# Cross attention's beginning: order and queues of the loads, staging of the weights, place of the first projection

## The chip, the cores and the metric

One core of one Trainium2 chip runs the whole kernel in one launch. The metric is the time of one execution on the device in microseconds (us); the kernel before takes 2432.62 us (median of three runs).

## The reference

x has 64 sequences of 32 tokens and 512 features; a context of 64 x 257 x 512 belongs to it. All is float32. Three blocks follow each other, each with a residual; the change is in the first:

```
xn   = layernorm(x)                                    # no gain, no bias
Sim  = xn@w1 [rows] + ctx@w2 [columns] + (xn*w3)@ctx^T + b_sim
A    = softmax(Sim, over the 257 context rows)
hq   = A @ ctx
Batt = softmax(max(Sim, over the context), over the 32 tokens)
bar  = Batt @ xn                                       # one row a sequence
x1   = x + concat(xn, hq, xn*hq, xn*bar) @ W_qv + b_qv # W_qv is 2048 x 512
x2   = x1 + linear attention and mixture of experts(layernorm(x1))
out  = x2 + top-k feed-forward(layernorm(x2))
```

## The kernel before, in words

`cross_attention` (from L113) works on 16 tiles of 128 tokens, four sequences each. SyncE, TensorE, ScalarE and VectorE each have an instruction stream of their own, written out by hand; semaphores tie them. There is no planner: the order in the source is the order on the engine. Tiles 0, 1, 14 and 15 are written out; tiles 2 to 13 run in a hardware loop over pairs (`in_pairs`, L276, and the loop at L261 on SyncE), with register addresses (`bass.ds`).

A tile's work: VectorE normalises (`norm`), TensorE transposes it into `ps_t` (L306), ScalarE copies to `hcT` (L385), VectorE makes the weighted copy `sim_w` (`weigh`, L467), TensorE multiplies with the transposed context `ctxT` (`similarities`, L316: 32 small products), VectorE takes the maximum (`highest`, L488), ScalarE the exponential `probs` (L381). TensorE transposes that (L328), ScalarE copies it to `probsT` (L397), and TensorE multiplies with the plain context `ctxN` (L339: the pooled rows, `ps_hq`; its end counts `hq_ps`). VectorE adds the 257th context row, `ctxR` (L512, L529), which gives `hq`; TensorE transposes it into `ps_hqt` (L347). The attention over tokens gives `bar` by way of `batt` and `barT` (L352, L417, L357, L421).

The projection with W_qv is `project(t, par, q)` for the four quarters q of the 2048 features. Each float32 factor is split into a rounded high part and a rest (`split_hi` on ScalarE L376, `split_lo` on VectorE L455), and `three_products` (L83 to L85) multiplies high by high, high by low and low by high: twelve products of 512 columns a quarter. Quarter 0 of tile t comes right behind its pooled rows; quarters 1 to 3 come in the next tile's turn, around the transposes of its `probs` and ahead of its pooled rows. In tile 0 W_qv itself has to be split: `r_hi` on ScalarE (L411, four instructions of 128x2048), `r_lo` on VectorE (L537). The raw quarters stand in the second buffers of `ctxT` and `ctxN`, so that tile 1's context is loaded only when the quarters that stand there are split (`wq_split`).

The layernorm's statistics of x (`statistics`, L443 and L445) come four tiles at a time: tiles 0 to 3 first of all, 4 to 7 at the end of W's splitting, 8 to 11 and 12 to 15 in tile 1, around `finish` (L473, the residual) and ahead of `hq`. The square root is taken twice on ScalarE (`deviations`, L370): tiles 0 to 3, then tiles 4 to 15 at the end of tile 1.

SyncE issues all loads on one queue: four tiles of x, the six constants (L223 to L228), context of tile 0 (`ctxT`, `ctxN`, four DMAs of `ctxR`), W's quarters (L245), x, then behind waits the context of tile 1 and x; from tile 2 on, the context of tile t is issued when `hq_ps` and `hq_done` of tile t - 2 have come (L231, L234, L238).

```
sp.wait_ge(wq_split, QUARTERS // 2)
load_ctxT(1, 1)
load_x(2)
sp.wait_ge(wq_split, QUARTERS)
load_ctxN(1, 1)
```

Of the kernel before, what the change touches and what calls it, by code (L numbers as in the profile page):

```python
# [17 lines left out]
F32 = mybir.dt.float32  # L18
# [3 lines left out]
ALU = mybir.AluOpType  # L22
# [90 lines left out]
def cross_attention(nc, dram, keep):  # L113
    with ExitStack() as stack:
# [41 lines left out]
        x1_mean_var = fr.sbuf("x1_mean_var", [P, 2])  # L156
# [11 lines left out]
        wq_in = [fr.sem(f"wq_in{q}") for q in range(4)]  # L168
# [44 lines left out]
        halves = [ctxT[1][:].rearrange("p c b j -> p (c b j)"), ctxN[1].rearrange("p b c d -> p (b c d)")]  # L213
        wq_raw = [halves[q // 2][:, q % 2 * DC * D:(q % 2 + 1) * DC * D].rearrange("p (k n) -> p k n", n=D) for q in range(QUARTERS)]
# [5 lines left out]
        def _(sp):  # L220
            sp.dma_start(x[:, 0:TILES_PER_GROUP, :],
                         dram["x"][0:GROUP, :].rearrange("(t p) d -> p t d", p=P)).then_inc(x_in[0], 16)
            sp.dma_start(ident[:], dram["ident"]).then_inc(small_in, 16)  # L223
            sp.dma_start(w_sim[:], dram["w_sim"]).then_inc(small_in, 16)
            sp.dma_start(b_sim[:], dram["b_sim"].partition_broadcast(P)).then_inc(small_in, 16)
            sp.dma_start(seq_of[:], dram["seq_of"]).then_inc(small_in, 16)
            sp.dma_start(b_qv[:], dram["b_qv"].partition_broadcast(P)).then_inc(small_in, 16)
            sp.dma_start(w1_row[:], dram["w1_row"].partition_broadcast(P)).then_inc(small_in, 16)  # L228

            def load_ctxT(t, par):  # L230
                sp.dma_start(ctxT[par][:], dram["ctxT"][bass.ds(t, 1)].rearrange("o p c b j -> p (o c) b j")).then_inc(ctxT_in[par], 16)  # L231

            def load_ctxN(t, par):
                sp.dma_start(ctxN[par], dram["ctxN"][bass.ds(t, 1)].rearrange("o p b c d -> p (o b) c d")).then_inc(ctxN_in[par], 16)  # L234

            def load_ctxR(t, par):
                for b in range(PER_TILE):
                    sp.dma_start(ctxR[par][b * SEQ:(b + 1) * SEQ, :],  # L238
                                 dram["ctxR"][bass.ds(t, 1), b].rearrange("o d -> (o d)").partition_broadcast(SEQ)).then_inc(ctxR_in[par], 16)

            load_ctxT(0, 0)
# [5 lines left out]
            def load_x(g):  # L247
                rows = slice(g * GROUP, (g + 1) * GROUP)
                sp.dma_start(x[:, g * TILES_PER_GROUP:(g + 1) * TILES_PER_GROUP, :],
                             dram["x"][rows, :].rearrange("(t p) d -> p t d", p=P)).then_inc(x_in[g], 16)  # L250
# [25 lines left out]
        def in_pairs(eng, tile):  # L276

            tile(0, 0, True, False)
            tile(1, 1, False, False)
            with eng.Fori(1, TILES // 2 - 1) as pair:  # L280
                tile(2 * pair, 0, False, False)
                tile(2 * pair + 1, 1, False, False)
            tile(TILES - 2, 0, False, False)
            tile(TILES - 1, 1, False, True)

        def is_second(t):
            return isinstance(t, int) and t == 1

        @block.tensor
        def _(pe):  # L290
            pe.wait_ge(small_in, 16 * 6)

            def project(t, par, q, first=False):

                pe.wait_ge(split_done, QUARTERS * t + q + 1)
                if first:
                    pe.wait_ge(wq_split, QUARTERS if q else 1)
# [25 lines left out]
            def tile(t, par, first, last_tile):  # L323
                if not first:
                    project(t - 1, 1 - par, 1)
# [4 lines left out]
                if not first:  # L330
                    project(t - 1, 1 - par, 2)
                    project(t - 1, 1 - par, 3)
# [11 lines left out]
                project(t, par, 0, first)  # L344
# [22 lines left out]
        def _(act):  # L367
# [1848 lines left out]
```

## Time and profile before

| | |
|---|---|
| runs | 2426.97, 2432.62, 2435.11 us |
| the profiled execution's own time | 2431.92 us |
| its span | 2430.2 us, 34,845 instructions |
| TensorE busy | 2346.5 us (97%) |
| VectorE busy | 1633.0 us (67%) |
| ScalarE busy | 1134.6 us (47%) |
| mean granted clock of TensorE | 0.986 |

Times are counted from the span's start. PE is TensorE, PEld its weight loads, DVE VectorE, ACT ScalarE, SPq SyncE's queue; L is a line of the kernel before. In a timeline a row has the start, the duration, engine, line, operation, output <- inputs and count; a bracket gives the engine's idle time just before and who released it. In a table of stretches each engine has its busy us and its number of instructions, in the order PE, PEld, DVE, ACT, POOL.

### The profile page before, as it was taken

Reading aid. Unit: us, or ns where it says so; the run is one execution under the profiler, and the core shown is the slowest. Engines: PE = TensorE matmul, PEld = TensorE weight load, DVE = VectorE, ACT = ScalarE, POOL = GpSimd, SP = SyncE. Lnnn points to the kernel's source line nnn. Section 1 sums busy time; section 2 is a strip of 40 time slices with the busy share of each in tenths; the row PEclk is TensorE's granted clock in tenths of the full one; section 3 lists DMA queues with packets and bytes.
Section 4 is the critical chain, followed back from the end, with each engine's and each line's share of the span. In section 5 each row is a group of like instructions: output and inputs, shape, how many; then the busy total and the mean of one; then the engine's idle time right before and its main releaser. Section 6 shows DMA issues by size and latency. Waiting matters only on the chain.

```text
span 2430.2 us, 34845 instructions
## 1 busy us (share of the span) xinstructions
PE 2346.5 (97%) x13344; PEld 1930.9 (79%) x13344; DVE 1633.0 (67%) x2645; ACT 1134.6 (47%) x1697; POOL 3.7 (0%) x5
## 2 busy tenths in 40 slices
PE   5999969999979999999999999999999999999999
PEld 3667668999968888888888888888888888777777
DVE  6766567787786657556575786575666757857763
ACT  3433253454464535354544555453545445544452
POOL 0000000000000000000000000000000000000000
PEclk8999989999988999999999999999999999999999
DMA  9766420000012111111111111111121111111211
GB/s 370 292 260 260 178 77 10 10 18 11 27 63 83 57 48 61 62 53 65 44 61 48 61 48 54 51 49 52 44 65 44 61 48 61 48 36 61 78 36 43
DMA packets 49249, 188.38 MB, mean 78 GB/s; under 512 B 7248, under 2 KB 7504, under 8 KB 45008
## 3 DMA queue, kind: packets, MB, share of 16 engines
q1 hardware_dynamic: 49104, 186.36, 21.7%
q8 instruction: 101, 1.65, 0.3%
q14 instruction: 44, 0.36, 0.0%
HBM read 177.95 MB, written 8.39 MB: 77 GB/s over the span
## 4 chain that ended last, share of the span: by engine, by line
PE 66%; DVE 3%; ACT 1%; issue 1%; ACTq 0%; DVEq 0%
PE ff_ps_down L83 11%; PE ff_ps_down L85 11%; PE ff_ps_down L84 11%; PE ff_ps_up L83 10%; PE ff_ps_up L85 10%; PE ff_ps_up L84 10%; PE ff_ps_lead L1491 1%; PE ff_ps_up L1521 1%; PE ff_ps_lead L1500 0%; DVE ff_stats L1853 0%; PE ff_ps_lead L1483 0%; DVE x_res L2010 0%; ACT ff_stage L1741 0%; DVE x_res L2012 0%; DVE ff_up_lo L1842 0%
## 5 line engine op out<-in xcount | busy, mean ns | idle before, releaser
L83 PE MATMUL ff_ps_up<-r_hi,ff_up_hi 128*128 128x512 f32 x1120 | 450.2, 402 | 3.6 <-DVE ff_up_lo L1842 2.0
L85 PE MATMUL ff_ps_up<-r_hi,ff_up_lo 128*128 128x512 f32 x1120 | 438.4, 391 | 0.0
L84 PE MATMUL ff_ps_up<-r_lo,ff_up_hi 128*128 128x512 f32 x1120 | 437.9, 391 | 0.0
L83 PE MATMUL ff_ps_down<-ff_down_hi,ff_hid_hi 128*128 128x512 f32 x864 | 340.2, 394 | 2.0 <-DVE x_res L2017 2.0
L85 PE MATMUL ff_ps_down<-ff_down_hi,ff_hid_lo 128*128 128x512 f32 x864 | 336.6, 390 | 0.0
L84 PE MATMUL ff_ps_down<-ff_down_lo,ff_hid_hi 128*128 128x512 f32 x864 | 336.3, 389 | 0.0
L2017 DVE SCALAR_TENSOR_TENSOR x_res<-ff_ps_down,moe_share,x_res 128x512 f32<-128x512 f32 x256 | 191.7, 749 | 186.4 <-PE ff_ps_down L85 183.7
L1998 DVE TENSOR_TENSOR ff_hid_lo<-ff_stage,ff_hid_hi 128x512 fp32r<-128x512 f32 x320 | 220.6, 689 | 142.6 <-ACT ff_stage L1741 140.0
L83 PEld LDWEIGHTS ff_ps_up<-r_hi,ff_up_hi 128*128 128x128 f32 x1120 | 212.1, 189 | 48.3 <-ACT ff_stage L1721 2.9
L85 PEld LDWEIGHTS ff_ps_up<-r_hi,ff_up_lo 128*128 128x128 f32 x1120 | 211.3, 189 | 44.9
L84 PEld LDWEIGHTS ff_ps_up<-r_lo,ff_up_hi 128*128 128x128 f32 x1120 | 211.8, 189 | 42.8
L1721 ACT ACTIVATE ff_stage<-ff_ps_up 128x512 f32<-128x512 f32 x80 | 46.9, 587 | 412.1 <-PE ff_ps_up L85 412.1
L1740 ACT ACTIVATE ff_hid_hi<-ff_stage,ff_up_bias 128x512 fp32r<-128x512 f32 x240 | 173.9, 725 | 127.7 <-DVE ff_stage L1977 70.6
L83 PEld LDWEIGHTS ff_ps_down<-ff_down_hi,ff_hid_hi 128*128 128x128 f32 x864 | 162.4, 188 | 35.8 <-DVE x_res L2017 3.0
L85 PEld LDWEIGHTS ff_ps_down<-ff_down_hi,ff_hid_lo 128*128 128x128 f32 x864 | 162.2, 188 | 34.2
L84 PEld LDWEIGHTS ff_ps_down<-ff_down_lo,ff_hid_hi 128*128 128x128 f32 x864 | 162.3, 188 | 33.4
L1741 ACT ACTIVATE ff_stage<-ff_stage,ff_up_bias 128x512 f32<-128x512 f32 x240 | 170.6, 711 | 0.0
L83 PE MATMUL ff_ps_down<-r_hi,ff_hid_hi 128*128 128x512 f32 x416 | 163.7, 393 | 0.0
L85 PE MATMUL ff_ps_down<-r_hi,ff_hid_lo 128*128 128x512 f32 x416 | 162.1, 390 | 0.0
L84 PE MATMUL ff_ps_down<-r_lo,ff_hid_hi 128*128 128x512 f32 x416 | 161.9, 389 | 0.0
L1656 ACT ACTIVATE ff_up_hi<-ff_sums 128x1024 fp32r<-128x1024 f32 x80 | 84.4, 1055 | 137.3 <-DVE ff_sums L1832 137.3
L1977 DVE TENSOR_TENSOR ff_stage<-ff_ps_up,ff_stage 128x512 f32<-128x512 f32 x80 | 55.0, 687 | 111.2 <-PE ff_ps_up L85 96.2
(292 smaller groups left out, 4207.1 us busy)
## 6 DMA issues: line engine op xcount, KB each, us to landing
passing<-up_w SPq DMA_DIRECT2D x80, 512.0 KB, 3.4
passing<-down_w SPq DMA_DIRECT2D x80, 512.0 KB, 3.4
xa_ctxT<-ctxT SPq DMA_DIRECT2D x16, 2056.0 KB, 8.2
passing<-ctxN SPq DMA_DIRECT2D x8, 2048.0 KB, 13.5
xa_ctxN<-ctxN SPq DMA_DIRECT2D x8, 2048.0 KB, 13.3
passing<-attn_w SPq DMA_DIRECT2D x5, 1024.0 KB, 5.7
x_res<-x SPq DMA_DIRECT2D x4, 1024.0 KB, 11.2
xa_ctxR<-ctxR SPq DMA_DIRECT2D x64, 64.0 KB, 11.3
```

Source lines behind the costliest of these rows:

```text
L83: pe.matmul(out, w_hi, m_hi, start=first, stop=False, skip_group_check=resumed)
L84: pe.matmul(out, w_hi, m_lo, start=False, stop=False, skip_group_check=resumed)
L85: return pe.matmul(out, w_lo, m_hi, start=False, stop=last, skip_group_check=resumed)
L1491: mm = pe.matmul(ps_lead[:, 0:logits], h_raw[:, DC * g + c, t * P:(t + 1) * P], w[:, c, :], start=c == 0, stop=c == DC - 1)
L1521: return pe.matmul(bank[:], shut[:, at:at + 1].to_broadcast([P, P]), left_outT[half][:], start=first, stop=True, skip_group_check=bank is ...
L1656: act.activation(up_hi[q % 2][:, 3:7], weight_sums, copy).then_inc(s["up_sum_hi"], 1)
L1721: act.activation(stage[0], chain_bank(q)[:], copy).then_inc(s["copied"], 1)
L1740: act.activation(hid_hi[:, g, f, :], src, func, bias=bias)
L1741: act.activation(stage[at], src, func, bias=bias).then_inc(s["hid_hi_done"], 1)
L1977: dve.tensor_tensor(stage[0], ps_2[:], stage[0], ALU.add).then_inc(s["added"], 1)
L1998: dve.tensor_tensor(hid_lo[:, g, f, :], stage[at], hid_hi[:, g, f, :].bitcast(F32), ALU.subtract).then_inc(s["hid_done"], 1)
L2017: a = dve.scalar_tensor_tensor(row, ps_down[t % 3][:], share[:, tile, e:e + 1], row, ALU.mult, ALU.add)
```

## The change

The edits, all in `cross_attention`:

- SyncE loads x of tile 0 alone first, then `ctxT` of tile 0, x of tiles 1 to 3, `ctxN` and `ctxR` of tile 0, W's quarters 0 and 1, `ctxT` of tile 1, quarters 2 and 3 (each when the quarter two before it is split), `ctxN` and `ctxR` of tile 1. It then waits for those two to land. The other x loads come four tiles at a time behind the context of tiles 2, 3 and 4.
- The six constants are issued on ScalarE's queue.
- W's quarters have two staging buffers of their own (`w_raw`), and are split one at a time: 0 ahead of `weigh(1)`, 1 behind the first product of features, 2 and 3 at the end of tile 0. Their high parts are likewise spread in ScalarE's order.
- In tile 0 quarter 0 of the projection comes behind the pooled attention (`barT`), and the similarities of tile 1 behind it. The maximum and the exponential of tile 1 move to the end of tile 0.
- Statistics: tile 0 alone, tiles 1 to 3 ahead of `highest(0)`, 4 to 7 in tile 2, then one tile each in tiles 3 to 10. Square roots: tile 0, tiles 1 to 3, then at the end of tiles 2, 6 and 10.
- The tile loops of all engines are written out, with constant addresses. The statistics of x1 go straight to their place, without a copy, with a wait on `x1_aggr_done` added.

```diff
-        x1_mean_var = fr.sbuf("x1_mean_var", [P, 2])
+        w_raw = fr.sbuf("w_raw", [P, 2, DC, D])
...
-        wq_in = [fr.sem(f"wq_in{q}") for q in range(4)]
+        wq_in = [fr.sem(f"wq_in{q}") for q in range(2)]
+        x_first_in = fr.sem("x_first_in")
...
-        halves = [ctxT[1][:].rearrange("p c b j -> p (c b j)"), ctxN[1].rearrange("p b c d -> p (b c d)")]
-        wq_raw = [halves[q // 2][:, q % 2 * DC * D:(q % 2 + 1) * DC * D].rearrange("p (k n) -> p k n", n=D) for q in range(QUARTERS)]
+        wq_raw = [w_raw[:, q % 2] for q in range(QUARTERS)]
...
+            def load_tiles(first, last, done):
+                sp.dma_start(x[:, first:last, :], dram["x"][first * P:last * P, :].rearrange("(t p) d -> p t d", p=P)).then_inc(done, 16)
...
+            load_tiles(0, 1, x_first_in)
+            load_ctxT(0, 0)
...
+            def load_w(q):
+                sp.dma_start(wq_raw[q], dram["W_qv"][q * D:(q + 1) * D, :].rearrange("(k p) n -> p k n", p=P)).then_inc(wq_in[q % 2], 16)
+
+            load_tiles(1, TILES_PER_GROUP, x_in[0])
             load_ctxN(0, 0)
             load_ctxR(0, 0)
-            for q in range(QUARTERS):
-                sp.dma_start(wq_raw[q], dram["W_qv"][q * D:(q + 1) * D, :].rearrange("(k p) n -> p k n", p=P)).then_inc(wq_in[q], 16)
-
...
-            load_x(1)
-            sp.wait_ge(wq_split, QUARTERS // 2)
+            load_w(0)
+            load_w(1)
             load_ctxT(1, 1)
-            load_x(2)
-            sp.wait_ge(wq_split, QUARTERS)
+            for q in range(2, QUARTERS):
+                sp.wait_ge(wq_split, q - 1)
+                load_w(q)
             load_ctxN(1, 1)
             load_ctxR(1, 1)
-            load_x(3)
-            with sp.Fori(0, TILES // 2 - 1) as pair:
-                for par in range(2):
-
-                    sp.wait_ge(hq_ps, 2 * pair + par + 1)
-                    load_ctxT(2 * pair + par + 2, par)
-                    load_ctxN(2 * pair + par + 2, par)
-
-                    sp.wait_ge(hq_done, 2 * pair + par + 1)
-                    load_ctxR(2 * pair + par + 2, par)
+            sp.wait_ge(ctxN_in[1], 16)
+            sp.wait_ge(ctxR_in[1], 64)
+            for t in range(2, TILES):
+
+                sp.wait_ge(hq_ps, t - 1)
+                load_ctxT(t, t % 2)
+                load_ctxN(t, t % 2)
+
+                sp.wait_ge(hq_done, t - 1)
+                load_ctxR(t, t % 2)
+                if t <= GROUPS:
+                    load_tiles(TILES_PER_GROUP * (t - 1), TILES_PER_GROUP * t, x_in[t - 1])
 
             sp.wait_ge(hq_ps, TILES - 1)
             for n in range(2):
                 sp.dma_start(staged(keep, n), dram["attn_w"][n].rearrange("(k p) n -> p k n", p=P)).then_inc(small_in, 16)
             sp.wait_ge(small_in, 16 * 8)
...
+        GROUP_TILES = [slice(0, 1), slice(1, TILES_PER_GROUP)] + [slice(TILES_PER_GROUP * g, TILES_PER_GROUP * (g + 1)) for g in range(1, GROUPS)]
+        STATISTICS_AT = {2: range(4, 8)} | {u - 5: range(u, u + 1) for u in range(8, TILES)}
+        DEVIATIONS_AT = {2: 2, 6: 3, 10: 4}
...
-                    pe.wait_ge(wq_split, QUARTERS if q else 1)
+                    pe.wait_ge(wq_split, q + 1)
...
-                project(t, par, 0, first)
+                if not first:
+                    project(t, par, 0)
...
-                if not last_tile:
+                if not first and not last_tile:
                     similarities(t + 1, 1 - par)
                 pe.wait_ge(barT_done, t + 1)
                 pe.transpose(ps_m[:, P:2 * P], barT[:], ident[:]).then_inc(bar_ps, 1)
                 if first:
-
-                    pe.wait_ge(wq_split, QUARTERS)
-
-            in_pairs(pe, tile)
+                    project(t, par, 0, first)
+                    similarities(t + 1, 1 - par)
+
+            for t in range(TILES):
+                tile(t, t % 2, t == 0, t == TILES - 1)
...
+            act.dma_start(ident[:], dram["ident"]).then_inc(small_in, 16)
+            act.dma_start(w_sim[:], dram["w_sim"]).then_inc(small_in, 16)
+            act.dma_start(b_sim[:], dram["b_sim"].partition_broadcast(P)).then_inc(small_in, 16)
+            act.dma_start(seq_of[:], dram["seq_of"]).then_inc(small_in, 16)
+            act.dma_start(b_qv[:], dram["b_qv"].partition_broadcast(P)).then_inc(small_in, 16)
+            act.dma_start(w1_row[:], dram["w1_row"].partition_broadcast(P)).then_inc(small_in, 16)
             act.wait_ge(eps_set, 1)
-            deviations(slice(0, TILES_PER_GROUP))
+
+            def weight_hi(q):
+                act.wait_ge(wq_in[q % 2], 16 * (q // 2 + 1))
+                act.activation(wq_hi[:, DC * q:DC * (q + 1), :], wq_raw[q], ACT.Copy).then_inc(wq_hi_done, 1)
+
+            deviations(GROUP_TILES[0])
             norm_copy(0, 0)
             act.wait_ge(hcT_done, 1)
             split_hi(0, 0, 0, True)
+            deviations(GROUP_TILES[1])
             exponentials(0)
...
+                if first:
+                    weight_hi(0)
                 if not last_tile:
                     norm_copy(t + 1, 1 - par)
-                if first:
-                    for q in range(QUARTERS):
-                        act.wait_ge(wq_in[q], 16)
-                        act.activation(wq_hi[:, DC * q:DC * (q + 1), :], wq_raw[q], ACT.Copy).then_inc(wq_hi_done, 1)
...
-                if not last_tile:
+                if first:
+                    weight_hi(1)
+                elif not last_tile:
                     exponentials(t + 1)
...
+                if first:
+                    exponentials(t + 1)
+                    weight_hi(2)
+                    weight_hi(3)
+                if t in DEVIATIONS_AT:
+                    deviations(GROUP_TILES[DEVIATIONS_AT[t]])
+
+            for t in range(TILES):
+                tile(t, t % 2, t == 0, t == TILES - 1)
 
         @block.vector
         def _(dve):
...
-                dve.bn_stats(x1_stats[:], x[:, bass.ds(t, 1), :].rearrange("p o n -> p (o n)")).then_inc(x1_stats_done, 1)
+                if t:
+                    dve.wait_ge(x1_aggr_done, t)
+                dve.bn_stats(x1_stats[:], x[:, t:t + 1, :].rearrange("p o n -> p (o n)")).then_inc(x1_stats_done, 1)
 
             def gather_statistics(t):
 
-                dve.bn_aggr(x1_mean_var[:], x1_stats[:]).then_inc(x1_aggr_done, 1)
-                dve.wait_ge(x1_aggr_done, t + 1)
-                dve.tensor_copy(keep["mean_var"][:, bass.ds(t, 1), :], x1_mean_var[:].unsqueeze(1))
+                dve.bn_aggr(keep["mean_var"][:, t, :], x1_stats[:]).then_inc(x1_aggr_done, 1)
...
-            statistics(0)
-            deviations(slice(0, TILES_PER_GROUP), 1)
+            statistics(range(0, 1))
+            deviations(0)
             dve.wait_ge(small_in, 16 * 6)
             norm(0, 0)
             weigh(0, 0)
             split_lo(0, 0, 0)
+            statistics(range(1, TILES_PER_GROUP))
             highest(0)
+
+            def weight_lo(q):
+                dve.wait_ge(wq_hi_done, q + 1)
+                dve.tensor_tensor(wq_lo[:, DC * q:DC * (q + 1), :], wq_raw[q], wq_hi[:, DC * q:DC * (q + 1), :].bitcast(F32), ALU.subtract).then_inc(wq_split, 1)
...
+                if first:
+                    deviations(1)
...
-                if is_second(t):
-                    statistics(2)
                 if not first:
                     finish(t - 1, 1 - par)
-                if is_second(t):
-                    statistics(3)
+                if t in STATISTICS_AT:
+                    statistics(STATISTICS_AT[t])
                 if not first:
                     dve.wait_ge(x_done, t)
...
+                if first:
+                    weight_lo(0)
                 if not last_tile:
                     weigh(t + 1, 1 - par)
                 if not first:
                     statistics_after(t - 1)
-                if first:
-                    for q in range(QUARTERS):
-                        dve.wait_ge(wq_hi_done, q + 1)
-                        dve.tensor_tensor(wq_lo[:, DC * q:DC * (q + 1), :], wq_raw[q], wq_hi[:, DC * q:DC * (q + 1), :].bitcast(F32), ALU.subtract).then_inc(wq_split, 1)
-                    statistics(1)
...
-                if not last_tile:
+                if first:
+                    weight_lo(1)
+                elif not last_tile:
                     highest(t + 1)
...
-                if is_second(t):
-                    deviations(slice(TILES_PER_GROUP, TILES), 2)
-
-            in_pairs(dve, tile)
+                if first:
+                    highest(t + 1)
+                    weight_lo(2)
+                    weight_lo(3)
+                if t in DEVIATIONS_AT:
+                    deviations(DEVIATIONS_AT[t])
+
+            for t in range(TILES):
+                tile(t, t % 2, t == 0, t == TILES - 1)
```

## Rows read from the trace of the kernel before

**Rows 1.** Busy time of each engine by stretch, then granted clock, DMA share, GB/s
```profile
0.00:60.00 60.00, 32.84 (x185) 19.42 (x185) 40.39 (x85) 18.85 (x30) 0.21 (x4) 0.89 0.97 370
...
30.10:34.00 3.90, 3.89 (x9) 3.12 (x10) 3.90 (x2) 3.18 (x2) 0.00 (x0) 0.50 1.13 393
...
76.10:92.66 16.56, 16.56 (x117) 11.64 (x116) 11.20 (x29) 5.30 (x14) 0.00 (x0) 1.00 0.71 271
...
257.99:274.40 16.41, 16.41 (x116) 11.51 (x115) 11.15 (x28) 5.30 (x14) 0.00 (x0) 1.00 0.70 273
```

**Rows 2.** Timeline of SyncE's queue: start us, duration us, what is issued
```profile
54.95 0.35 SPq L231 DMA_DIRECT2D xa_ctxT<-ctxT  x1
...
76.12 0.35 SPq L231 DMA_DIRECT2D xa_ctxT<-ctxT  x1
```

**Rows 3.** Waits of TensorE from 34 to 300 us: sum us, times, longest
```profile
PE xa_ps_sim L316 <- DMA xa_ctxT<-ctxT: 4.3, 1, 4.3
PE xa_ps_hqt L347 <- DVE xa_hq L529: 2.8, 1, 2.8
```

**Rows 4.** DMA issues at 7.5, 8.1, 32.2, 41 us, time to landing
```profile
L245 SPq DMA_DIRECT2D xa_ctxT<-W_qv x2: 503/622/741, 7.5 to 8.1; - x2
...
DMA to landing us min/median/max: 17.1/18.1/19.2
...
xa_ctxT<-ctxT SPq DMA_DIRECT2D x1, 2056.0 KB, 7.8
...
xa_ctxR<-ctxR SPq DMA_DIRECT2D x4, 64.0 KB, 19.0
```

**Rows 5.** Timeline of VectorE and ScalarE, 22 to 45 us
```profile
22.14 0.55 DVE L512 TENSOR_SCALAR xa_ctxR<-xa_ctxR,xa_probs,xa_row_rec 128x512 f32<-128x512 f32 x1 [1.18 <-DMA xa_ctxR<-ctxR]
...
32.65 1.91 ACT L411 ACTIVATE r_hi<-xa_ctxN 128x2048 fp32r<-128x2048 f32 x1 [0.72 <-DMA xa_ctxN<-W_qv]
...
34.60 2.29 DVE L537 TENSOR_TENSOR r_lo<-xa_ctxN,r_hi 128x2048 fp32r<-128x2048 f32 x1 [0.23 <-ACT r_hi L411]
...
36.81 0.69 DVE L443 BATCH_NORM_STATS2 xa_stats<-x_res 128x6 f32<-128x512 f32 x1
...
40.37 0.18 DVE L445 BATCH_NORM_AGGREGATE xa_mean_var<-xa_stats 128x2 f32<-128x6 f32 x1
...
43.87 0.42 DVE L488 TENSOR_REDUCE xa_neg_max<-xa_ps_sim 128x1 f32<-128x257 f32 x1 [2.14 <-PE xa_ps_sim L316]
...
44.70 0.19 ACT L381 ACTIVATION_READ_ACCUMULATOR xa_probs<-xa_ps_sim,xa_neg_max 128x1 f32 x1
```

**Rows 6.** Instructions grouped by line, 76.1 to 92.66 us: busy, mean ns
```profile
L455 DVE TENSOR_TENSOR xa_feats_lo<-xa_feats,xa_feats_hi 128x512 fp32r<-128x512 f32 x3 | 2.1, 689 | 0.3 <-ACT xa_feats_hi L376 0.2
```

**Rows 7.** Timeline of TensorE, tiles 0 and 1
```profile
30.11 0.76 PE L83 MATMUL xa_ps_out<-r_hi,xa_feats_hi 128*128 128x512 f32 x1 [4.91 <-DVE r_lo L537]
...
34.86 0.60 PE L347 MATMUL xa_ps_hqt<-identity,xa_hq 128*128 128x128 f32 x4
...
61.87 3.44 PE L316 MATMUL xa_ps_sim<-xa_ctxT,xa_sim_w 128*32 128x257 f32 x32
```

**Rows 8.** Timeline of all engines, 68 to 93 us
```profile
68.43 1.28 ACT L370 ACT_TABLE_LOAD   x1
...
70.05 1.28 ACT L397 ACT_TABLE_LOAD   x1
...
73.98 1.92 PE L339 MATMUL xa_ps_hq<-passing,xa_probsT 128*32 128x512 f32 x16
...
77.17 1.12 DVE L467 TENSOR_SCALAR xa_sim_w<-xa_hcT,xa_w_sim 128x128 f32<-128x128 f32 x4 [0.34 <-ACT xa_hcT L385]
...
79.86 1.92 PE L316 MATMUL xa_ps_sim<-xa_ctxT,xa_sim_w 128*32 128x257 f32 x32
...
92.62 0.75 DVE L529 SCALAR_TENSOR_TENSOR xa_hq<-xa_ps_hq,xa_row_rec,xa_ctxR 128x512 f32<-128x512 f32 x1 [1.18 <-PE xa_ps_hq L339]
```

**Rows 9.** DMA queues of the whole run: packets, MB, share of 16 engines
```profile
q8 instruction: 101, 1.65, 0.3%
```

More of the change, by code:

```diff
@@ L220, in _ @@
         def _(sp):
[L221 to L228, printed above, removed]
+            def load_tiles(first, last, done):
+                sp.dma_start(x[:, first:last, :], dram["x"][first * P:last * P, :].rearrange("(t p) d -> p t d", p=P)).then_inc(done, 16)
             def load_ctxT(t, par):
-                sp.dma_start(ctxT[par][:], dram["ctxT"][bass.ds(t, 1)].rearrange("o p c b j -> p (o c) b j")).then_inc(ctxT_in[par], 16)
+                sp.dma_start(ctxT[par][:], dram["ctxT"][t:t + 1].rearrange("o p c b j -> p (o c) b j")).then_inc(ctxT_in[par], 16)
+            load_tiles(0, 1, x_first_in)
+            load_ctxT(0, 0)
             def load_ctxN(t, par):
-                sp.dma_start(ctxN[par], dram["ctxN"][bass.ds(t, 1)].rearrange("o p b c d -> p (o b) c d")).then_inc(ctxN_in[par], 16)
+                sp.dma_start(ctxN[par], dram["ctxN"][t:t + 1].rearrange("o p b c d -> p (o b) c d")).then_inc(ctxN_in[par], 16)
             def load_ctxR(t, par):
@@ L238, in load_ctxR @@
                     sp.dma_start(ctxR[par][b * SEQ:(b + 1) * SEQ, :],
[L239 to L241 removed]
+                                 dram["ctxR"][t:t + 1, b].rearrange("o d -> (o d)").partition_broadcast(SEQ)).then_inc(ctxR_in[par], 16)
+            def load_w(q):
+                sp.dma_start(wq_raw[q], dram["W_qv"][q * D:(q + 1) * D, :].rearrange("(k p) n -> p k n", p=P)).then_inc(wq_in[q % 2], 16)
+            load_tiles(1, TILES_PER_GROUP, x_in[0])
             load_ctxN(0, 0)
             load_ctxR(0, 0)
[L244 to L254 removed]
+            load_w(0)
+            load_w(1)
             load_ctxT(1, 1)
[L256 to L257 removed]
+            for q in range(2, QUARTERS):
+                sp.wait_ge(wq_split, q - 1)
+                load_w(q)
             load_ctxN(1, 1)
             load_ctxR(1, 1)
[L260 to L269 removed]
+            sp.wait_ge(ctxN_in[1], 16)
[8 more added lines that the diff above has]
+                    load_tiles(TILES_PER_GROUP * (t - 1), TILES_PER_GROUP * t, x_in[t - 1])
             sp.wait_ge(hq_ps, TILES - 1)
@@ L274, in _ @@
             sp.wait_ge(small_in, 16 * 8)
[L276 to L287, printed above, removed]
+        GROUP_TILES = [slice(0, 1), slice(1, TILES_PER_GROUP)] + [slice(TILES_PER_GROUP * g, TILES_PER_GROUP * (g + 1)) for g in range(1, GROUPS)]
+        STATISTICS_AT = {2: range(4, 8)} | {u - 5: range(u, u + 1) for u in range(8, TILES)}
+        DEVIATIONS_AT = {2: 2, 6: 3, 10: 4}
         @block.tensor
@@ L324, in tile @@
                 if not first:
-                    project(t - 1, 1 - par, 1)
+                    project(t - 1, 1 - par, 1, t == 1)
                 pe.wait_ge(probs_done, t + 1)
@@ L330, in tile @@
                 if not first:
-                    project(t - 1, 1 - par, 2)
-                    project(t - 1, 1 - par, 3)
+                    project(t - 1, 1 - par, 2, t == 1)
+                    project(t - 1, 1 - par, 3, t == 1)
                 pe.wait_ge(probsT_done, t + 1)
@@ L427, in tile @@
                     split_hi(t + 1, 1 - par, 0)
-                if is_second(t):
-                    deviations(slice(TILES_PER_GROUP, TILES))
-            in_pairs(act, tile)
+                if first:
[6 more added lines that the diff above has]
+                tile(t, t % 2, t == 0, t == TILES - 1)
         @block.vector
@@ L435, in _, with statistics @@
             dve.memset(eps[:], EPS).then_inc(eps_set, 1)
-            def statistics(g):
-                dve.wait_ge(x_in[g], 16)
-                for t in range(g * TILES_PER_GROUP, (g + 1) * TILES_PER_GROUP):
+            def statistics(tiles):
+                dve.wait_ge(x_in[tiles.start // TILES_PER_GROUP] if tiles.start else x_first_in, 16)
+                for t in tiles:
                     if t:
@@ L445, in statistics, with deviations @@
                     dve.bn_aggr(mean_var[:, t, :], stats[:]).then_inc(aggr_done, 1)
-            def deviations(tiles, count):
+            def deviations(g):
+                tiles, count = GROUP_TILES[g], g + 1
                 dve.wait_ge(std_done, count)
@@ L457, in norm @@
             def norm(t, par):
-                dve.tensor_scalar(xn[par][:].rearrange("p (o n) -> p o n", o=1), x[:, bass.ds(t, 1), :], mean_var[:, bass.ds(t, 1), 0], rstd[:, bass.ds(t, 1)], ALU.subtract, ALU.mult).then_inc(xn_done, 1)
+                dve.tensor_scalar(xn[par][:].rearrange("p (o n) -> p o n", o=1), x[:, t:t + 1, :], mean_var[:, t:t + 1, 0], rstd[:, t:t + 1], ALU.subtract, ALU.mult).then_inc(xn_done, 1)
                 dve.wait_ge(xn_done, t + 1)
                 dve.tensor_tensor_reduce(hq[:], xn[par][:], w1_row[:], 1.0, 0.0, ALU.mult, ALU.add, accum_out=w1_dot[:]).then_inc(dot_done, 1)
-                dve.tensor_tensor(x[:, bass.ds(t, 1), :], x[:, bass.ds(t, 1), :], b_qv[:].rearrange("p (o n) -> p o n", o=1), ALU.add)
+                dve.tensor_tensor(x[:, t:t + 1, :], x[:, t:t + 1, :], b_qv[:].rearrange("p (o n) -> p o n", o=1), ALU.add)
             def weigh(t, par):
```

3 lines of the change are left out of this document (1 added, 2 removed).

## The prediction

> **What bounds the kernel now.** I read first the busy times by stretch. In one steady tile of cross attention TensorE is busy for all of its 16.56 us, at full granted clock, and the DMA engines for 0.70; in the first 60 us TensorE is busy for only 32.8 and the DMA engines for 0.97 [rows 1]. So the steady tiles wait for TensorE and the beginning for loads. The queue of SyncE marks the tiles: it issues a context load when the pooled rows of a tile (`ps_hq`) stand in PSUM, after tile 1 at 54.95 and after tile 2 at 76.12 [rows 2]. Those 21.2 us are 4.6 more than a steady tile. From 34 us on, TensorE's waits are two large ones, 4.3 us for the context of tile 1 and 2.8 us for tile 1's `hq` on VectorE [rows 3]. Whatever the change brings must come from before 76 us; everything behind, linear attention and the feed-forwards included, only shifts.
>
> **Loads.** The transfers finish nearly in the order of issue. W's quarters 0 and 1 land at 7.5 + 17.1 = 24.6 and 8.1 + 19.2 = 27.3, so a quarter takes 2.7 us; the context of tile 1 takes 7.8 us from issue, of which some 5 are transfer [rows 4]. VectorE stands still at 22.14 until tile 0's last context rows (`ctxR`) are in, and quarter 3 arrives at 32.65 [rows 5]. Ahead of `ctxR` of tile 0 the change leaves the same bytes: it reorders them, and the six constants go through ScalarE's queue. What it can gain there is the idle share of the DMA engines, 0.03 x 60 = 1.8 us at most [rows 1], and nothing at least; the first transfer's own latency keeps part, and I take 0.8. So `ctxR` lands at 21.3, W0 at 23.8, W1 at 26.5, and tile 1's context (behind W1, where it had waited for W's splitting) at about 31.6 instead of 40. The earlier first norm buys little: `highest(0)` now stands behind the statistics of tiles 1 to 3, whose x arrives after the first context, and the chain through `ctxR` ends last either way. Taking the constants out of SyncE's queue saves six issues there; ScalarE has the time, as its first work waits for VectorE.
>
> **Tile 0, VectorE and ScalarE.** A quarter's high part takes 1.91 us on ScalarE, its low part 2.29 on VectorE; the maximum with the exponential runs from 43.87 to 44.89, 1.0 [rows 5]; an elementwise pass is 0.69 [rows 6]; `weigh` is 1.12 [rows 8]. In the new order: high(0) 23.8 to 25.7, low(0) to 28.0, `weigh(1)` to 29.1, product and split to 30.5, low(1) to 32.8 (its high part is there by 29.7), one product and three splits to 35.5, `highest(1)` and the exponential to 36.6, high(2) to 38.5, low(2) to 40.8, low(3) to 43.1. SyncE issues W2 at 28.0 and W3 at 32.8, when staging is free; they land at 34.3 and 37.5, before ScalarE wants them (36.6, 38.5). That cover is about 1 us for W3; lost, it costs what it is late.
>
> **Tile 0 and 1, TensorE.** The first projection, twelve products after a wait, took from 30.11 to 34.86, 4.75 us, with the clock granted at 0.50 (1.2 GHz) for its first 3.9 us [rows 1, 7]. A quarter at full pace is (16.56 - 1.92 for similarities - 1.92 for pooled rows - 1.8 for transposes) / 4 = 2.7. Now: quarter 0 from 28.1 to 32.9, similarities(1) to 34.9, quarter 1 to 37.6; then TensorE waits for low(2) until 40.8, with two transposes in between: 2.9 us idle. A wait of 2.76 us at 58 us was followed by similarities that took 3.44 instead of 1.92 [rows 7], so I take quarter 2 as after a wait: 4.75, to 45.6; quarter 3 to 48.3; pooled rows(1) to 50.2. That is 4.7 before the 54.95 of now. Bounds for the slow pace: nothing, or 2.0 as taken.
>
> **The next context.** SyncE now waits for tile 1's `ctxN` and `ctxR` to land (about 43.3 and 44.4) before it issues the context of tile 2; behind this wait stand all later loads. At 44.4 + 7.8 = 52.2 it lands, wanted at 54.2 (50.2 + norm transposes, quarter, transposes). Two us of cover.
>
> **Tile 2.** Its statistics for tiles 8 to 15 no longer stand before `hq` of tile 1, so the wait of 2.8 and the slow similarities behind it (1.5) go, with 0.3 of smaller gaps: 4.6. In exchange four tiles' statistics now stand ahead of `hq(2)`. Four took from 36.81 to 40.55, 3.7 us [rows 5]. VectorE has 1.18 us idle there, so `hq` is 2.6 later; `weigh` follows it and ended 1.6 before the similarities began, so TensorE waits 1.0 [rows 8]. The single ones in tiles 3 to 10 (0.94 each) fit into the 1.18.
>
> **Square roots.** Three instead of one in the running tiles. Each is two table loads and 0.3: 68.43 to 71.33, 2.9 us on ScalarE ahead of `probsT` [rows 8]. `probsT` (0.4) still ended at 71.7, and the pooled rows that want it began at 73.98, at the end of TensorE's own work: 2.3 of cover, free. The Trainium skill, page "ScalarE: Activation LUTs", section "What ACT_TABLE_LOAD costs", has a drain of about 1.4 us behind each load, which would speak against this part; here the second load starts 0.02 us after the square root, so I see no drain.
>
> **Unrolling and small things.** The tile loop of all queues is written out, ten tiles more of code. Tiles 14 and 15 are written out already, and the stretch of tile 14 has TensorE at 16.41 of 16.41 [rows 1], as busy as a looped tile, so neither gain nor loss; VectorE's copy of the x1 statistics (0.2 us a tile) goes off the path, and the added wait on `x1_aggr_done` finds its work done. W's own staging costs only memory. Sum: 4.7 + 4.6 - 1.0 = **8.3 us**. The profiled execution took 2431.9 (span 2430.2), 0.7 below the median of the runs; from the median 2432.6 - 8.3 = 2424.3.
>
> **The rivals.** (A) The forecast, 0.50. (B) TensorE keeps its pace over the wait at 38 to 41 us: 2.0 more, gain 10.3, 2422.3. For it: no row shows a wait of this length at full pace, but the two transposes cut it; against it the 58 us wait. 0.17. (C) Tile 2's context comes late. `ctxR` of tile 2 took 19.0 us from issue behind other loads [rows 4]; were tile 1's, issued from about 34 to 35, in at 49, context 2 lands at 56.8 instead of 52.2, TensorE waits 2.6 and then runs slow similarities, 1.5: gain 4.2, 2428.4. At 46 the cover is gone. For it, the wait is new and everything is behind it; against it, less stands ahead of these rows now. 0.22. (D) ScalarE drains behind each table load for as long as the load itself, 1.28: two per square root, 2.6 more against the cover of 2.3, 0.3 a time, 0.8 in all: gain 7.5, 2425.1; the rows at 68 us are against it, 0.03 [rows 8]. It is the rule of the Trainium skill named above, put to this kernel. (E) Slower: instruction fetch. The instruction queue moves 1.65 MB in 101 packets for the 34,845 instructions [rows 9], about 16 KB for 250 of them, so ten written-out tiles add about a packet of TensorE's code each, among DMA engines 0.70 busy. If each holds TensorE up by 0.83 us the gain is gone; at 1.6 us (small transfers took 19.0 behind loads, so it could be more) the kernel is 7.7 slower, 2440.3. Against it: tiles 0 and 1 are written out under the fullest load and TensorE has only the two large waits there [rows 3]. 0.08. The Trainium skill, page "Runtime: NRT & Kernel Launch", section "Instruction fetch mechanics", has the fetch run ahead and the stall at taken branches instead, which would make the loop's end the dear place; the looped tile above is as full as the written-out one, so I count no gain from it.
>
> **How the numbers follow.** What a measurement of this kernel can tell from no change is about 0.3%, 7.3 us: the forecast lies only 1 us beyond it. Of A, 0.7 is faster; of B nearly all; of C 0.1; of D half; of E 0.9 is slower. That is 0.35 + 0.16 + 0.02 + 0.01 = 0.54 faster, 0.07 slower, the rest 0.39 same. The range goes from B with 1 us more from the loads and 3 us of run scatter, 2418, to C without the 0.8 and with 2 us of scatter, 2431.
>
> **What would show it.** Right: tile 1's context no longer waited for; pooled rows(1) near 50 and pooled rows(2) near 67.8; a wait of about 3 us before quarter 2 of tile 0's projection and slow products behind it; a 1 us wait in tile 2. Wrong: a wait for `ctxT` of tile 2, an interval above 16.6 in tiles 4 to 13, a shift behind linear attention that differs from the one at tile 3, or W2/W3 landing after ScalarE is ready.

## The result, and the profile after

The changed kernel takes 2427.15 us (median of 13 runs, 2424.82 to 2428.11) against 2431.28 of the one before in the same runs: ratio 0.9983, 95% interval [0.9975, 0.9992], some 4 us less. A second timing, below, gave 0.9978 [0.9969, 0.9987], 5.6 us by the medians. The forecast was a gain of 8.3 us, to 2424.3. The measured time lies in the range, and the gain is real, but it is about 0.2%: half to two thirds of what was forecast, and below the 0.3% that the forecast took as its line between faster and same.

The profiled execution has a span of 2425.9 us. The timeline of the changed kernel, last constant and first norm (line numbers are the changed kernel's):

```profile
3.20 0.56 ACTq L379 DMA_DIRECT2D xa_w_row<-w_row  x1
3.74 0.69 DVE L447 BATCH_NORM_STATS2 xa_stats<-x_res 128x6 f32<-128x512 f32 x1 [2.88 <-DMA x_res<-x]
...
6.35 0.16 DVE L454 RECIPROCAL xa_rstd<-xa_rstd 128x1 f32<-128x1 f32 x1 [1.71 <-ACT xa_rstd L357]
...
19.23 0.55 DVE L463 TENSOR_SCALAR xa_xn<-x_res,xa_mean_var,xa_rstd 128x512 f32<-128x512 f32 x1 [12.71 <-DMA xa_w_row<-w_row]
```

The x of tile 0 arrives early, as meant: statistics at 3.74, the reciprocal at 6.35. Then VectorE stands for 12.7 us, because `w1_row`, the last of the constants on ScalarE's queue, lands at 3.2 + 15.9 = 19.1. The first norm begins at 19.23; before the change it began at 11.86:

```profile
11.86 0.55 DVE L458 TENSOR_SCALAR xa_xn<-x_res,xa_mean_var,xa_rstd 128x512 f32<-128x512 f32 x1
```

The view of DMA queues from 1.2 to 19.1 us shows who had the engines (packets, MB, share):

```profile
q1 hardware_dynamic: 1076, 5.62, 82.0%
q10 hardware_dynamic: 864, 0.61, 10.7%
```

and that of the issues from 3.1 to 3.6 us the time from issue to landing:

```profile
xa_w_row<-w_row ACTq DMA_DIRECT2D x1, 256.0 KB, 15.9
```

q1 is SyncE's queue, q10 is ScalarE's. 0.6 MB of constants took the whole stretch while 5.6 MB of context, x and weights went past. From there the timeline of TensorE (the last two rows are SyncE's queue, the marks of [rows 2]):

```profile
48.49 0.77 PE L83 MATMUL xa_ps_out<-r_hi,xa_feats_hi 128*128 128x512 f32 x1 [3.78 <-DVE r_lo L509]
...
55.54 1.92 PE L324 MATMUL xa_ps_hq<-xa_ctxN,xa_probsT 128*32 128x512 f32 x16
...
57.52 0.35 SPq L225 DMA_DIRECT2D xa_ctxT<-ctxT  x1
...
73.98 0.35 SPq L225 DMA_DIRECT2D xa_ctxT<-ctxT  x1
```

The pooled rows of tile 1 stand at about 57.5, later than the 54.95 of [rows 2], those of tile 2 at 73.98 against 76.12. The two large waits of [rows 3] are gone; one of 3.8 us for W's low part is there instead.

A second profiled execution of the same kernel (it belongs to the second timing) shows how far one trace can be trusted here:

```profile
48.33 0.47 PE L83 MATMUL xa_ps_out<-r_hi,xa_feats_hi 128*128 128x512 f32 x1 [2.50 <-DVE r_lo L509]
...
55.97 0.35 SPq L225 DMA_DIRECT2D xa_ctxT<-ctxT  x1
...
72.44 0.35 SPq L225 DMA_DIRECT2D xa_ctxT<-ctxT  x1
```

The same wait is 2.5 us in it, and both marks are 1.5 us earlier. Differences of this size between the marks of two single traces are therefore not evidence of a cause.

The steady tiles, by stretches, in the first of the two traces:

```profile
73.98:90.86 16.88, 16.87 (x116) 11.47 (x117) 14.10 (x36) 8.04 (x17) 0.00 (x0) 1.00 1.02 402
90.86:107.33 16.47, 16.47 (x116) 11.56 (x117) 11.78 (x29) 5.29 (x14) 0.00 (x0) 1.00 0.98 361
```

A tile takes 16.47 us; before, the marks of SyncE's queue in tiles 3 to 13 are 16.51 to 16.56 apart. The interval behind the pooled rows of tile 2, where four tiles' statistics stand ahead of `hq`, is 0.4 longer. When the last context load is done and the next block's weights are issued, the changed kernel is 2.4 us ahead (272.00 against 274.37; in the second trace 270.47, 3.9 us ahead). The rest of the 4.3 us between the spans arises later, in stages whose code is the same.

### The profile page after: what moved, and what is told of

Same layout as the page of the kernel before. It is cut to its first block, busy times and chain, and to the rows that moved or that the text cites. A ratio compares the mean times of both kernels' runs of the same rounds, so it can differ in the third digit from the quotient of the medians.

```text
span 2425.9 us, 34342 instructions
## 1 busy us (share of the span) xinstructions
PE 2342.0 (97%) x13326; PEld 1927.5 (79%) x13344; DVE 1629.2 (67%) x2632; ACT 1132.8 (47%) x1699; POOL 3.7 (0%) x5
## 4 chain that ended last, share of the span: by engine, by line
PE 66%; DVE 3%; ACT 1%; issue 1%; ACTq 0%; DVEq 0%
PE ff_ps_down L83 11%; PE ff_ps_down L85 11%; PE ff_ps_down L84 11%; PE ff_ps_up L83 10%; PE ff_ps_up L85 10%; PE ff_ps_up L84 10%; PE ff_ps_lead L1505 1%; DVE ff_stats L1867 0%; PE ff_ps_lead L1497 0%; PE ff_ps_up L1535 0%; PE ff_ps_lead L1514 0%; DVE x_res L2024 0%; ACT ff_stage L1755 0%; DVE x_res L2026 0%; DVE ff_up_lo L1856 0%
## 5 line engine op out<-in xcount | busy, mean ns | idle before, releaser
L84 PEld LDWEIGHTS ff_ps_down<-ff_down_lo,ff_hid_hi 128*128 128x128 f32 x864 | 162.3, 188 | 33.3
```

Source lines behind the costliest of these rows:

```text
L84: pe.matmul(out, w_hi, m_lo, start=False, stop=False, skip_group_check=resumed)
```

## The experiments

All times are medians in us. The runs were timed in three groups, each on a chip of its own and together with the kernel before, whose medians were 2432.9, 2432.89 and 2433.04: the first four experiments, the next four, the last three. Between groups the ratio to the kernel before is the fairer figure. "The base" is from here on the changed kernel with its constants back on SyncE's queue. Each kernel has one profiled execution unless two are named.

**Constants back on SyncE's queue** (the changed kernel otherwise):

```diff
             load_tiles(0, 1, x_first_in)
+            sp.dma_start(ident[:], dram["ident"]).then_inc(small_in, 16)
+            ...
+            sp.dma_start(w1_row[:], dram["w1_row"].partition_broadcast(P)).then_inc(small_in, 16)
             load_ctxT(0, 0)
-            act.dma_start(ident[:], dram["ident"]).then_inc(small_in, 16)
-            ...
```

> The changed kernel with the six constants back on SyncE's queue, behind x of tile 0 and ahead of the first context. In the changed kernel the last constant landed at 19.1 us and the first norm began at 19.23 (before: 11.86). Theory T1, the constants share the DMA engines with SyncE's large loads and lose: they now land by about 6 us, the first norm begins at 6.5 to 9, the pooled rows of tile 2 stand near 67 to 69 (73.98 changed, 76.12 before), and the kernel is 7 to 9 us under the one before, 3 to 5 under the changed one. Theory T2, tile 0 is bound by its context rows and by W whatever the first norm does: pooled rows of tile 2 stay within 1 us of 74.

2421.79, ratio 0.9960 [0.9947, 0.9972]. Its timeline:

```profile
3.54 0.44 SPq L233 DMA_DIRECT2D xa_w_row<-w_row  x1
...
8.70 0.55 DVE L463 TENSOR_SCALAR xa_xn<-x_res,xa_mean_var,xa_rstd 128x512 f32<-128x512 f32 x1 [2.57 <-DMA xa_w_row<-w_row]
...
22.68 0.55 DVE L522 TENSOR_SCALAR xa_ctxR<-xa_ctxR,xa_probs,xa_row_rec 128x512 f32<-128x512 f32 x1 [1.22 <-DMA xa_ctxR<-ctxR]
...
25.16 1.91 ACT L384 ACTIVATE r_hi<-xa_w_raw 128x2048 fp32r<-128x2048 f32 x1 [2.79 <-DMA xa_w_raw<-W_qv]
...
39.19 4.54 DVE L509 TENSOR_TENSOR r_lo<-xa_w_raw,r_hi 128x2048 fp32r<-128x2048 f32 x2 [2.18 <-ACT r_hi L384]
...
41.63 0.77 PE L83 MATMUL xa_ps_out<-r_hi,xa_feats_hi 128*128 128x512 f32 x1 [3.62 <-DVE r_lo L509]
```

`w1_row` lands at 3.5 + 5.1, the first norm begins at 8.70, and what bounds tile 0 is what the prediction named: the last context rows (22.7, foretold 21.3), W's first quarter (25.16, foretold 23.8), then ScalarE and VectorE in turn. (In the row at 39.19 two low parts are merged; the first, low(2), ends at about 41.5.) The mark of tile 1's pooled rows is at 52.18, of tile 2's at 68.63. T1 holds, T2 falls: the queue of the constants costs 4 to 5 us of the gain. By the ratio the base is 9.7 us under the kernel before, a little more than the 7 to 9 expected.

**Constants on ScalarE's queue alone**, in the kernel before (the same six lines moved, nothing else):

> The kernel before with one edit: the six constants are issued on ScalarE's queue. T1: the first norm moves from 11.86 to 17 to 20 us, and the kernel is 2 to 6 us slower than before. T2: the first norm moves, but the kernel stays within 1 us, as the splitting of W hides it.

2437.99, ratio 1.0033 [1.0021, 1.0045]. `w1_row` lands at 3.8 + 17.5 = 21.3, the first norm begins at 21.46, and the last mark of SyncE's queue in this block is at 282.35 against 274.37, 8 us late. The span is only 4.2 us longer (2434.4); one stretch of the feed-forwards, treated below, gives most of the difference back. So this part of the change, alone, is a loss of 5 us by the medians and 8 by the ratio, in or above the expected 2 to 6.

**Loads wait for the constants**, which stay on ScalarE's queue:

```diff
             load_tiles(0, 1, x_first_in)
+            sp.wait_ge(small_in, 16 * 6)
             load_ctxT(0, 0)
```

> The changed kernel, constants still on ScalarE's queue, but SyncE waits until they have landed before it issues the first context and all later loads. T1 (contention with the loads of the other queue): the last constant lands within 3 to 4 us of its issue at 3.2, the first norm begins at 6.5 to 7.5. Rival T3 (ScalarE's queue is slow by itself, or the broadcasts are): it still takes over 10 us to land.

A single execution, 2426.16; the row of the last constant in its view of DMA issues:

```profile
xa_w_row<-w_row ACTq DMA_DIRECT2D x1, 256.0 KB, 3.5
```

3.5 us instead of 15.9, on the same queue, and the first norm begins at 6.68. T3 falls: neither ScalarE's queue nor the broadcasts are slow by themselves; the loads that SyncE has outstanding beside them make them late. The six issues took ScalarE about as long as they take SyncE (0.41 to 0.46 each, against 0.42 to 0.49). The loads were held until 6.6 us for it, and the pooled rows of tile 2 stand at 68.32, as early as in the base.

**The loops written out, alone**, in the kernel before (`bass.ds(t, 1)` becomes `t:t + 1`, the hardware loops plain ones):

> The kernel before with one edit: the tile loops written out, addresses constant. The prediction's step (no effect): tile interval stays 16.53 to 16.56 and the time within 1 us. Rival, the loop cost something: the changed kernel's interval of 16.47 shows here too, 12 x 0.06 = 0.7 us less. Rival, instruction fetch: intervals above 16.6 and a slower kernel.

2431.88, ratio 0.9997 [0.9987, 1.0006]. The tile interval is 16.47 (76.11, 92.57, 109.04, ...) and the last mark 273.71, 0.66 ahead. The small rival holds and the step "no effect" nearly: 0.06 a tile, which the timing can't tell from nothing. No instruction fetch shows up as a wait of TensorE.

**Statistics out of tile 1, alone**, in the written-out kernel (tiles 8 to 15 one a tile, in tiles 3 to 10; their square roots move with them, to the end of tiles 1, 6 and 10):

```diff
-                if is_second(t):
-                    statistics(2)
                 if not first:
                     finish(t - 1, 1 - par)
-                if is_second(t):
-                    statistics(3)
+                if t + 5 in range(8, TILES):
+                    statistics_of(t + 5)
```

> The kernel before, unrolled, with one more edit: the statistics of tiles 8 to 15 leave tile 1 and come one a tile in tiles 3 to 10, with square roots at the end of tiles 1, 6 and 10. Against the unrolled kernel (pooled rows of tile 2 at 76.11, 1 us under the one before). The prediction's step: the 2.6 us wait for hq of tile 1 and the slow similarities behind it go, pooled rows of tile 2 at 71.5 to 72.5, time 4 to 5 us under the one before. Rival: another wait (context of tile 2, landed at about 57) takes its place and less than 2 us come.

2426.7, ratio 0.9977 [0.9967, 0.9986]. Tile 2's pooled rows stand at 70.42 instead of 76.11, 5.7 us. Not all of that is the edit's: tile 1's stand at 53.96 against 56.54 in the written-out kernel and 54.95 in the one before, though up to there none of the edits touches what TensorE waits for. The edit is in the interval from tile 1 to tile 2: 16.46 us, against 21.17 in the kernel before and 19.57 in the written-out one. In the timeline the similarities behind the vanished wait are at full pace:

```profile
57.11 0.60 PE L342 MATMUL xa_ps_hqt<-identity,xa_hq 128*128 128x128 f32 x4
...
57.88 1.92 PE L311 MATMUL xa_ps_sim<-xa_ctxT,xa_sim_w 128*32 128x257 f32 x32
```

1.92 against the 3.44 of [rows 7]. Against the kernel before the step is worth 4.7, where 4.6 were counted. Against the written-out kernel it is 3.1: there the wait for `hq` was 2.6 us, and the similarities behind it took 1.94 all the same. So the 1.5 for the slow pace was there in one trace and not in the other.

**First projection back in its old place**, on the base with the constants on SyncE's queue:

```diff
-                if not first:
-                    project(t, par, 0)
+                project(t, par, 0, first)
...
-                if first:
-                    project(t, par, 0, first)
-                    similarities(t + 1, 1 - par)
```

(with the similarities of tile 1 ahead of `barT`'s transpose again.)

> The changed kernel with its constants on SyncE's queue (pooled rows of tile 2 at 68.63, about 2421.8), and the first projection quarter and the similarities of tile 1 back at their old places in tile 0. Theory: quarter 0 waits for its low part (29.4) ahead of the transposes of hq, which were done at 27.5, so ScalarE and VectorE get hq and bar some 4 to 6 us later and the whole is 3 to 6 us slower. Rival: the splitting of W is what sets the end of tile 0 in both orders, and the time stays within 1 us.

2427.43, ratio 0.9979 [0.9970, 0.9987]: against its base, timed in another group, 5.6 us more by the medians and 4.6 by the ratios. The transposes of `hq` begin at 34.89 instead of 26.52, with VectorE 4.8 us idle for the copy behind them; pooled rows of tile 2 at 73.39 against 68.63. The first theory holds: this part of the change is worth some 5 us.

**Four staging buffers**, same base: quarters 2 and 3 in the part of x that is loaded only in tiles 3 and 4, no `wait_ge(wq_split, ...)` on SyncE, high(2) ahead of the exponential. Each quarter has a semaphore of its own, and ScalarE's wait on `eps_set` is dropped, as the wait behind it covers it (both not shown).

```diff
-        wq_raw = [w_raw[:, q % 2] for q in range(QUARTERS)]
+        wq_raw = [w_raw[:, q] if q < 2 else x[:, 4 * q:4 * q + 4, :] for q in range(QUARTERS)]
...
             for q in range(2, QUARTERS):
-                sp.wait_ge(wq_split, q - 1)
                 load_w(q)
...
-                    exponentials(t + 1)
                     weight_hi(2)
+                    exponentials(t + 1)
```

> The same base, with four staging buffers: quarters 2 and 3 of W are staged in the parts of x that are loaded only in tiles 3 and 4, so SyncE doesn't wait for wq_split, and ScalarE takes high(2) ahead of the exponential of tile 1. (The wait on eps_set is dropped, the wait behind it covers it.) If the wait of 3.6 us before quarter 2 hangs on the late high part: it shrinks to 1 to 2 us, TensorE may keep its pace behind it, pooled rows of tile 2 at 63.5 to 67, 2 to 5 us under the base. Rival: VectorE's passes or the load of tile 1's ctxN set it, and it stays within 1 us of the base.

2421.69, ratio 0.9950 [0.9936, 0.9964]. The wait before quarter 2 is 0.75 us:

```profile
37.33 4.55 DVE L506 TENSOR_TENSOR r_lo<-x_res,r_hi 128x2048 fp32r<-128x2048 f32 x2 [0.44 <-ACT r_hi L381]
...
39.77 0.47 PE L83 MATMUL xa_ps_out<-r_hi,xa_feats_hi 128*128 128x512 f32 x1 [0.75 <-DVE r_lo L506]
```

and the pooled rows of tile 2 stand at 64.90, 3.7 ahead of the base. So the wait hung on the late high part. In the base ScalarE began high(2) at 37.26, with no wait for its load, as soon as the exponential ahead of it was done; that speaks for the order on ScalarE as the cause, but the run changes order and staging together. Little of the 3.7 reached the end: none by the medians (2421.69 against 2421.79), 2.4 us by the ratios, whose intervals overlap.

**The same without SyncE's wait for tile 1's loads** (`ctxN_in[1]`, `ctxR_in[1]`):

> As the kernel with four staging buffers, but SyncE doesn't wait for tile 1's ctxN and ctxR to land before it issues the context of tile 2. If the cover of that wait holds (prediction: 2 us), the time is the same within 1 us; if the earlier tile 1 has used it up, it is 1 to 3 us faster. Rival: the earlier issue mixes with the loads of tile 1, whose ctxR then lands later, and nothing or a loss comes.

2421.78, ratio 0.9959 [0.9945, 0.9973]; pooled rows of tile 2 at 63.95, 1 us earlier, which two traces of one kernel can differ by as well. The intervals of the last two timings overlap, and so do those of the base, so three kernels were timed together.

**Three on one chip**: the changed kernel, the base, and the last one.

> The changed kernel itself, beside the next two on one chip, so that the three can be set against each other. 3 to 5 us under the one before, as in its own runs.

> The changed kernel with its constants on SyncE's queue, second timing: 8 to 11 us under the one before and 4 to 7 under the changed one.

> Four staging buffers and no wait for tile 1's loads, second timing. Its pooled rows of tile 2 stood 4.7 us ahead of the version with only the constants moved (63.95 against 68.63). If that reaches the end, 12 to 16 us under the one before. Rival: the stages behind give it back through TensorE's clock, and it ties with the version with only the constants moved (medians 2421.78 and 2421.79 on different calls).

2427.43, 0.9978 [0.9969, 0.9987]; 2423.16, 0.9964 [0.9950, 0.9978]; 2418.09, 0.9948 [0.9934, 0.9961]. The last one is the fastest kernel found, 9.3 us under the changed one and 15 under the one before by the medians (12.7 by the ratio). The base is 4.3 us under the changed kernel, and no execution of the one reaches those of the other (2421.37 to 2424.60 against 2426.00 to 2428.51): on one chip, this is what the constants' queue costs. Against the base the last kernel is 5 us ahead here, again with no overlap of the single executions (2417.78 to 2421.30), but level by the ratios of the earlier groups (0.9959 and 0.9960), and the intervals overlap. So its order to the base is likely (the traces say 4.6 to 4.7 us at tile 2 both times) but not settled.

## Why the prediction was right or wrong

**What bounds the beginning.** Right: nearly all that the block gains it gains before the mark of tile 2, and it is a matter of loads and of the chain through W's splitting.

**The two terms of the sum.** The sum was 4.7 by tile 1, 4.6 more by tile 2, less 1.0. The second term came: from tile 1 to tile 2 the changed kernel takes 16.46 us (57.52 to 73.98; 16.47 in its second trace) against 21.17, 4.7 us. The first term did not come at all: tile 1's mark, foretold for 50.2, is at 57.52 (55.97 in the second trace) against 54.95, a loss of 2.6 (1.0) us. That the timing still shows half to two thirds of the forecast gain is luck in part: the block ends only 2.4 to 3.9 us ahead, and 2 us more came in a later stage that the sum had at nothing.

**The constants: the step that failed.** The prediction had them arrive in time because "ScalarE has the time", which is about the issuing engine; it bounded the move at 0 to 1.8 us of gain, with no bound below nothing. It speaks of an earlier first norm, and has no term for when the constants land, though they were now in a second queue beside 5.6 MB. What the runs showed in its place: `w1_row` lands 15.9 us after its issue, and the first norm is 7.4 us later than before. The first norm came at 19.2 where the base has it at 8.7, and tile 0's `hq` at 33.3 instead of 25.7. None of the rivals named it either; the one that ended slower, instruction fetch, was nowhere to be seen. The Trainium skill, page "DMA: Bandwidth & Descriptors", section "Issuing engines are not separate DMA queues", says that DMAs from several issuing engines run on the same 16 DMA engines and interleave there, and that another issuer saves only issue time. Its section "Queues, rings and completion order" says that each DMA engine takes turns between the queues it has work for, packet by packet. The trace agrees on the sharing, and it fits the turns: 864 packets went beside 1,076, near one for one, but a packet of the constants carries 0.7 KB and one of the loads 5.2. That the turns are the cause is argued, not shown; that the loads beside them make the constants late is shown, by the two runs that part them (3.5 us with the loads held back, 5.1 ahead of them on SyncE's queue).

**What the failed step cost.** With the constants moved back, the sum can be read against the base: pooled rows of tile 2 foretold for 67.8 and seen at 68.63 (68.43 in the second trace); the changed kernel has 73.98 (72.44). So 4.0 to 5.4 us of the forecast 8.3 went there. The near hit at tile 2 is luck in part: tile 1's mark came 2 us late (52.18 for 50.2), and the 1.0 us stop in front of tile 2 did not come there.

**Order of the splitting.** The chain was right link by link, about 1 us late: in the base low(0), low(1), low(2) end at 29.4, 33.8 and 41.5 (foretold 28.0, 32.8, 40.8). The 0.8 us credited to the loads didn't come: W's first quarter was in only by 25.2, 0.6 later than before. W's fourth quarter landed 0.3 us after ScalarE was ready for it in both kernels (waits of 0.34 and 0.28), one of the prediction's own signs of being wrong; high(3) still ended by the time low(2) did, so it cost nothing.

**The wait before quarter 2 and the pace behind it.** Between the forecast and rival B no single trace decides. In the base the wait is 3.6 us (2.9 foretold) with slow products behind it, more than counted: the clock row reads 0.50 for 41.6 to 46.6 and the products come 0.43 us apart until 47.7, fourteen of them, and 3.1 us are lost where 2.0 were counted. In the changed kernel's first trace, after a wait of 3.8 us, it is seven. In its second trace, after 2.5 us, it is none, as rival B had it: the products come 0.23 us apart with the clock granted at 1.00. There the slow products, some eight of them, fell in the first projection, ahead of the wait: TensorE came to the wait later, and it was shorter by 1.3 us, so they cost next to nothing. In the run whose loads wait for the constants two products are fast behind a wait of 3.6 us, and then seven slow ones follow. How many are slow behind such a wait, and whether any is, isn't fixed by the wait's length; what fixes it stays open.

**First projection of tile 0.** It was counted at 4.75, as after a wait; in the base and in the changed kernel's first trace it ran at full pace, in 2.9 to 3.0 us (29.54 to 32.51, 36.52 to 39.45). That offset the later start. In the changed kernel's second trace it took 4.5 (36.23 to 40.72), and with four staging buffers it ran slow too, so its pace isn't tied to its place, nor to the kernel.

**Context of tile 2.** Rival C fell: no wait for `ctxT` of tile 2 in either kernel, though the load was issued only at 52.48. The 2 us of cover were enough. Taking the wait away, once tile 1 came earlier, brought 1 us at tile 2, too little to be told from what two traces of one kernel differ by.

**Tile 2 and the square roots.** The statistics moved were worth 4.7 where 4.6 were counted. The stop in tile 2 was 0.4 instead of 1.0, and it fell into the interval behind the pooled rows of tile 2, not ahead of them as the sum had put it. The square roots cost nothing: the intervals of tiles 6 and 10, which hold one each, are 16.47 like the rest. So rival D fell.

**Rival E's sum.** 1.65 MB in 101 packets for 34,845 instructions is 47 bytes each, so a packet of 16 KB holds some 345 of them, not 250. It changes nothing: the written-out tiles show no wait for their code.

**What shifts.** The prediction had everything behind only shift. Not so, and its own list names a differing shift as a sign of being wrong. From the issue of `w_dw`, the first of the next block's small loads (306.95 in the kernel before), to the end of the span, the kernel before took 2123.3 us (2430.2 - 306.95) and the nine others profiled ahead of the last three lay between 2119.4 and 2125.3, with the same code. Part of it is seen at the start of the feed-forwards, between the same two loads of `up_w` in each. Here are the stretch of the kernel before and that of the base:

```profile
728.40:809.70 81.30, 79.33 (x358) 66.48 (x357) 54.58 (x91) 43.42 (x64) 0.00 (x0) 0.92 0.22 75
```

```profile
721.72:799.39 77.67, 75.94 (x358) 63.26 (x357) 54.52 (x91) 43.22 (x64) 0.00 (x0) 0.96 0.26 78
```

The same 358 products, 3.6 us apart, with the clock granted at 0.92 and 0.96. In the changed kernel it is 79.3. This is why a gain of 2.4 at the end of cross attention reads as 4.3 in the span. With four staging buffers the stretch took 80.95, 3.3 us more than in the base, which nearly takes back the 3.7 gained at tile 2 in that trace; with the constants alone moved it took 77.92. It is no fixed property of the kernel: the last kernel, profiled twice, took 77.69 and 79.32 (clock 0.96 and 0.94). What decides that the slow stretch is longer or shorter stays open.

## What to carry to other kernels

Here the small loads that the first norm waits for belonged ahead of the large ones on the same queue; on another engine's queue they shared the DMA engines with what the first queue had outstanding, and landed 15.9 us after issue instead of 5.1. Moving an issue off one sequencer must be costed by when the data lands, with the bytes that are in flight beside it. And a part that is worth 5 us can hide one that costs 5: run each alone, or undo each, before the sum is trusted. Marks inside the trace part an effect from what later stages add to it, but two traces of one kernel differed by 1.5 us at such a mark, so a smaller difference needs more than one trace.

## What the runs showed of the hardware

A 6 KB load (`w_sim`) on the second queue took 8.0 us from issue beside the large loads, 2.2 on SyncE's queue ahead of them. Written-out tiles ran at 16.47 us against 16.51 to 16.56 in the loop, about 0.4%. Behind a wait of 3.6 to 3.8 us TensorE ran seven products at 1.2 GHz in one kernel and fourteen in another. The changed kernel ran the first projection at 2.4 GHz (granted clock 1.00, 36.3 to 39.2 us) and began quarter 2 at 1.2 (0.50, 48.4 to 51.2) in one execution, and the other way round in another; the second was 1.5 us ahead at the end of tile 1.
